# Vision pipeline on one core: the third dense layer of the last image pass one slot later

### What is the reference?

```python
x1 = spectral_conv(h, w1, w2)                       # forward and inverse FFT, 12 x 12 modes kept
x2 = jnp.einsum('bchw,oc->bohw', h, conv_w[i]) + conv_b[i][None, :, None, None]
h = jnp.transpose(x1 + x2, (0, 2, 3, 1))
h = layer_norm(h, ln_g[i], ln_b[i])                 # last layer: no gelu here
...
h = gelu(h @ fc1_w + fc1_b)
h = gelu(h @ fc2_w + fc2_b)
h = h @ fc3_w + fc3_b
return h[..., 0]
```

### What was edited?

`fc3` on TensorE and its `finish` on VectorE get a lag of 7 slots where they had 6, and so move from the odd slots to the even ones. By then the two halves of `fc2` of the following unit have gone through `late`: `fc3` waits for two more GELU copies, and `fc2` counts the bias copies that it waits for by the new order.

```diff
@@ final_pass, VectorE
                 def body(q):
                     for s in range(GROUPS):
-                        finish(*q.back(s, 6))
+                        finish(*q.back(s, 7))
                         z_copy(q + 1, s)
                         normalise(*q.back(s, 2))
                         affine(*q.back(s, 3))
@@ final_pass, TensorE, fc2
                         n = unit(q, g) * 2 + pair
                         wait(pe, fc1_gelu, n + 1)
                         wait(pe, fc2_gelu, n)
-                        wait(pe, out_biased, n // 4)
+                        wait(pe, out_biased, (unit(q, g) - 1) // 2)
@@ final_pass, TensorE, fc3
                     if q.exists and g % 2 == 1:
                         pair = unit(q, g) // 2
-                        wait(pe, fc2_gelu, pair * 4 + 4)
+                        wait(pe, fc2_gelu, min(pair * 4 + 6, QUADS * GROUPS * 2))
@@ final_pass, TensorE, body
                         at = q + 1
                         fc1(*q.back(s, 4))
-                        fc3(*q.back(s, 6))
+                        fc3(*q.back(s, 7))
                         inverse_rows(q, s)
                         prepare(at, s, q.n * GROUPS + s - 3)
```

### What did one profiled run look like?

How to read it: one execution, slowest core, us unless ns; L and a number is a source line. 1 busy time by engine, 2 the same in 40 slices (tenths; PEclk the granted TensorE clock), 3 DMA queues, 4 the chain that set the end, 5 groups by cost and what they waited for, 6 DMA issues and landing times. The chain is left out here.

```text
span 12325.2 us, 207585 instructions
## 1 busy us (share of the span) xinstructions
PE 11744.5 (95%) x63008; PEld 7365.8 (60%) x63008; DVE 9473.3 (77%) x22777; ACT 8497.3 (69%) x17701; POOL 4384.4 (36%) x3372
## 2 busy tenths in 40 slices
PE   9989999998998999996998599999999999999999
PEld 5557767776776444443886455555555555555555
DVE  7768877886887555556888388888888888888887
ACT  6647765774774666664997377777777777777776
POOL 9958876884884444442000011111111111111110
PEclk9999999998998999998999799999999999999999
DMA  3345545555655111110000500000000000000000
GB/s 111 111 145 174 178 159 179 183 169 170 184 169 173 49 49 49 46 45 14 1 0 7 161 7 8 14 8 14 8 14 8 14 8 14 8 14 8 7 8 12
DMA packets 752332, 831.69 MB, mean 67 GB/s; under 512 B 637648, under 2 KB 684496, under 8 KB 713808
## 3 DMA queue, kind: packets, MB, share of 16 engines
q1 hardware_dynamic: 744336, 781.00, 20.8%
q10 hardware_dynamic: 6912, 37.75, 0.8%
HBM read 449.17 MB, written 369.43 MB: 66 GB/s over the span
## 5 line engine op out<-in xcount | busy, mean ns | idle before, releaser
L2262 PE MATMUL ff_kvp<-ff_w,ff_table 128*128 128x512 f32 x8192 | 4220.2, 597 | 0.3 <-ACT ff_kvt L2149 0.2
L2183 ACT ACTIVATE ff_e<-ff_sump,ff_minus 128x512 f32<-128x512 f32 x4096 | 2813.1, 687 | 1268.0 <-PE ff_sump L2254 1255.4
L2099 DVE SCALAR_TENSOR_TENSOR ff_w<-ff_sump,ff_e 128x512 f32<-128x512 f32 x4096 | 2790.2, 685 | 652.1 <-ACT ff_e L2183 609.8
L2254 PE MATMUL ff_sump<-ff_zt,ff_pick 128*128 128x512 f32 x4096 | 3211.0, 784 | 2.4 <-DVE ff_w L2099 1.5
L682 POOL TENSOR_TENSOR p_rstd<-p_ssq,p_power 128x16 f32<-128x16 f32 x768 | 2222.6, 2900 | 533.2 <-DVE p_ssq L704 519.3
L2262 PEld LDWEIGHTS ff_kvp<-ff_w,ff_table 128*128 128x128 f32 x8192 | 1435.1, 190 | 715.1 <-issue 594.8
L2254 PEld LDWEIGHTS ff_sump<-ff_zt,ff_pick 128*128 128x128 f32 x4096 | 775.9, 189 | 1066.2 <-issue 746.9
L1005 POOL TENSOR_TENSOR p_rstd<-p_ssq,p_power 128x16 f32<-128x16 f32 x256 | 744.1, 2907 | 933.4 <-DVE p_ssq L1064 933.4
L834 PEld LDWEIGHTS p_acc<-p_wconv,p_hin 128*128 128x128 f32 x6144 | 753.0, 193 | 428.5 <-issue 428.3
L2017 POOL TENSOR_TENSOR ff_nthr<-ff_minus,ff_thr 128x1 f32<-128x1 f32 x512 | 96.8, 189 | 2424.6 <-DVE ff_thr L2090 2424.6
L834 PE MATMUL p_acc<-p_wconv,p_hin 128*128 128x128 f32 x6144 | 879.5, 287 | 0.0
(11 more groups left out here) (267 smaller groups left out, 22923.9 us busy)
## 6 DMA issues: line engine op xcount, KB each, us to landing
h_odd<-p_hout SPq DMA_DIRECT2D x64, 2048.0 KB, 6.4
p_hin<-h_odd SPq DMA_DIRECT2D x64, 2048.0 KB, 10.3
h_even<-p_hout SPq DMA_DIRECT2D x64, 2048.0 KB
p_hin<-h_even SPq DMA_DIRECT2D x64, 2048.0 KB, 9.3
spectrum_in<-p_xq SPq DMA_DIRECT2D x1024, 36.0 KB, 1.8
m_xi<-spectrum_in SPq DMA_DIRECT2D x48, 768.0 KB, 6.1
spectrum_out<-m_yo ACTq DMA_DIRECT2D x48, 768.0 KB, 5.3
p_yq<-spectrum_out SPq DMA_DIRECT2D x512, 72.0 KB, 8.4
```

The source lines that it names most:

```text
L2099: dve.scalar_tensor_tensor(out=w[:, c % 4, :], in0=sump[c % 3][:, :], scalar=0.0, in1=e[:, c % 4, :], op0=ALU.is_ge, op1=ALU.mult).then_in ...
L2183: act.activation(e[:, c % 4, :], sump[c % 3][:, :], ACT.Exp, bias=minus8[:, 0:1]).then_inc(exped, 1)
L2254: pe.matmul(sump[c % 3][:, :], pick[:, place % 2, c % 8, :], zt[:, b.parity, place, :], start=True, stop=True).then_inc(summed, 1)
L2262: pe.matmul(kvp[:, :], table[:, b.u, c, :], w[:, c % 4, :], start=(c == 0), stop=(c == KCH - 1)).then_inc(kv_made, 1)
```

### How long did it take before?

| | |
|---|---|
| median of 3 runs | 12321.87 us (12318.31 to 12328.34) |
| profiled execution | 12327.04 us, span 12325.2 us |
| granted TensorE clock, mean | 0.974 of full speed |
| TensorE matmul busy, whole span | 11744.5 us (95%) |
| VectorE busy | 9473.3 us (77%) |
| ScalarE busy | 8497.3 us (69%) |
| GpSimd busy | 4384.4 us (36%) |

### Faster or slower?

New time over old: 0.9951, so close to no change.

The changed kernel takes 12263.74 us (median of five executions, 12257.35 to 12266.63) against 12321.87 us: 58.1 us less. The ratio is 0.9951, with a 95% interval of 0.9936 to 0.9965. The profiled span went from 12325.2 to 12264.8 us, 60.4 us less.

The account below looks back on a forecast made before the run. The last image pass was taken as bound by TensorE, its only listed wait the bias copy of `late`: 32 x 1.71 = 55 us, 58.5 by the page's total, less about 2, gives 12,267 us, range 12,256 to 12,290.

Parts of the forecast that it names:

- the inverse transform, placed between the third and the second layer, covers the copy: TensorE, even slots: inverse transform (1.13 us) and preparation outlast VectorE's 0.75 us bias copy and hand-overs, so the wait goes.
- the 0.96 us term: Slot 7, which prepares nothing: TensorE idles 0.96 us a quad before the second layer; the change removes it.
- The other two terms: Odd slots with a preparing transpose between third and second layer: TensorE idles 0.38 us, two times a quad; this goes.
- The mis-sized step: Last image pass: two times 0.38 plus 0.96 is 1.71 us a quad, times 32 gives 55 us won.
- about 2 us taken off: Deducted from the gain; in slot 7 the second layer meets the last GELU directly, an estimated 0.05 us.
- No new wait: Third layer on TensorE: the GELU it starts with ends while the first dense layer runs, so no new wait opens.
- The prediction's rival: Uneven slots make TensorE wait elsewhere for ScalarE or VectorE: 12,322 us, or 12,350 us; within 0.2% 0.06, slower 0.03.
- The drain at the end: End of the last image pass: the drain was said to keep its length.

### Why was the prediction right, and by how much it under-read the stops?

**The main cause.** The change won 58.1 us (12321.87 to 12263.74 us), and it won them at one place: the second dense layer no longer waits for VectorE to empty the PSUM bank that it shares with the third. The trace before has 58.5 us of TensorE idle time there, the trace after 2.9 us, and from the first to the last product of the second layer the last image pass took 60.2 us less. The pass is bound by TensorE: the stretch from 4,400 to 5,500 us went from 1063.77 us of busy TensorE to 1100.00.

**It is the position of the products, not the lag.** The prediction said that the inverse transform, placed between the third and the second layer, covers the copy. With the lag of 7 slots kept but the inverse transform put ahead of the third layer, two waits of 0.38 us a quad came back and the kernel took 12304.17 us, 40 us of the 58 lost again. 28 of these 40 us are the waits; the other 12 or so are a cost of the order itself, told in the last section. With VectorE's copy made twice, the kernel before grew by 100 us and the changed kernel by 14 us (11 us by the length of a quad), as the products between the layers account for.

**The terms of the sum.** The prediction took two stops of 0.38 us and one of 0.96 us a quad. Moving only the pair of the slot that prepares nothing gave 12293.2 us, 32 us less than before; this is the 0.96 us term, in 32 quads, and two waits of 0.4 us a quad were left in its trace. The other two terms are the rest.

**The mis-sized step.** The prediction multiplied the idle time printed in the trace: 1.71 us a quad, 55 us. With the page's total of 58.5 us in its place, which holds the 2.9 us that stayed, and about 2 us taken off, its sum ran from 53 to 56.5 us. From start to start of the products the stops are longer. The trace before, the third layer (L1205) and what stands beside it in slot 5, then in slot 7:

```profile
4904.01 1.06 PE L1205 MATMUL p_late<-p_g,p_pack 128*32 128x512 f32 x8
...
4905.01 0.66 PE L1145 MATMUL p_turnp<-p_pack,p_z 128*128 128x128 f32 x4
...
4915.75 1.14 PE L1186 MATMUL p_fc1p<-p_hln,p_pack 32*128 32x512 f32 x8
...
4916.84 1.07 PE L1205 MATMUL p_late<-p_g,p_pack 128*32 128x512 f32 x8
```

In slot 7 the third layer started at 4916.84 and the second at 4918.87, 2.03 us, where unhindered products follow one another after 1.00: 1.03 us lost, 0.96 printed as idle. In slot 5 the second layer started at 4906.04, 2.03 us after the third as well; these hold the third layer (1.00 us) and the short transposes, which take 0.59 us to the next start where nothing waits: 0.44 us lost, 0.38 printed. The full quad says the same: from the second layer in slot 7 at 4035.55 us to that at 4918.87 us lie 17 quads of the kernel before, 51.96 us each; after, from 4029.14 to 4930.64 us lie 18 quads, 50.08 us each. 1.88 us times 32 is 60 us, as much as the pass shrank by (60.2 us). The forecast of 12,267 us came 3 us too slow. That is within the spread of the executions (9 us after), so the times alone do not show the step; the traces do, with 60 us against the 55 taken. The Trainium skill ("TensorE: Matmul & The Clock Gate", "Step-by-step: what each phase is for") states that a product's drain overlaps the fill of the next one. The rows fit it: the third layer shows as 1.06 us busy, but 1.00 us to the next start, and a stop loses that 0.06 us besides its idle time. They do not measure the drain, since the profile models where a product ends.

**No new wait.** The prediction's rival was that slots of uneven length would make TensorE wait for ScalarE or VectorE, at no gain or up to 12,350 us, a figure that no row stood behind. The slots did become uneven (4.63 to 7.52 us from first layer to first layer, where it had been 6.21 to 6.66 us), and TensorE did not wait: the last GELU of a slot hangs on the same products as before, and the third layer starts 0.05 us after it ends. In the slot that prepares nothing, after the change:

```profile
4929.51 1.14 PE L1186 MATMUL p_fc1p<-p_hln,p_pack 32*128 32x512 f32 x8
...
4930.64 1.08 PE L1196 MATMUL p_late<-p_g,p_pack 128*64 128x512 f32 x4
```

The second layer now starts 1.13 us after the first, where the third had started 1.09 us after it (4915.75 to 4916.84): 0.04 us, for which the prediction had allowed 0.05 us. The drain at the end kept its length: from the first dense layer of the last slot 7 to the last third layer it took 31.47 us before and 31.44 us after.

**The bank.** The Trainium skill ("Perfetto Trace Analysis", "Matmuls") advises to rotate independent product groups through different PSUM banks, so that the copy out of one overlaps the next product. The change gets that overlap with one bank, since the products put in between write other tiles of PSUM: in the trace after, the copy from 4912.12 us on runs beside the inverse transform, which starts at 4911.98. A second bank for the third layer was not tried; the pass already allots eight PSUM tiles of 512 elements a partition.

### What carries over to other kernels?

When two layers share one accumulator bank, measure the bank's round trip from the start of the writer to the start of the next writer (here 2.03 us for a 0.75 us copy) and put products that write elsewhere, worth at least as much, between them; a slot that lacks such filler pays the most, so look at the odd one out first. A stage of a software pipeline can be given another lag, and so move to the slots that have filler, as long as what it waits for is still ready by then (here the third layer starts 0.05 us after the GELU that it waits for). Size a stop by the spacing of starts against the unhindered spacing, since the printed idle time of back-to-back products reads it short, here by about 0.06 us a stop.

### What did the hardware show that was not expected?

The order of groups on TensorE has a price without any wait. The third layer, the inverse transform and the preparing products take 2.94 us in that order and 3.14 us with the first two exchanged; behind the inverse transform the first weight load (48 rows) runs 0.43 us ahead of its product, behind the third layer (128 rows) it starts with it. In 32 quads that was 13 us of the 40 us that the exchange cost. The Trainium skill ("TensorE: Matmul & The Clock Gate", "The mechanism" of Part 3) says that a weight load overlaps products in flight only when the row groups differ. At first sight that fits: the last product of the inverse transform uses rows 64 to 112 and the preparing products rows 0 to 47, while the third layer uses all 128. Two other places of the trace after do not fit it:

```profile
4910.99 0.16 PEld L1205 LDWEIGHTS p_late<-p_g,p_pack 128*32 128x32 f32 x8 [0.77 <-ACT p_g L1109]
4910.99 1.07 PE L1205 MATMUL p_late<-p_g,p_pack 128*32 128x512 f32 x8
...
4942.73 0.96 PEld L1141 LDWEIGHTS p_turnp<-p_pack,p_yq 48*128 48x128 f32 x8 [0.76 <-issue]
4942.73 1.16 PE L1141 MATMUL p_turnp<-p_pack,p_yq 48*128 48x128 f32 x8
```

All eight weight loads of the third layer, on 128 rows, are done in 0.16 us, while its own products on the same 128 rows go on for 1.07 us, so that loads for the later of them overlap the earlier ones. And behind the first dense layer, whose last product uses rows 96 to 127, the first load for rows 0 to 47 does not run ahead. So the 0.20 us and the order that costs them are measured, but their cause stays open; different row groups alone are not it.
